# The residual's transposes move from TensorE to VectorE blocks placed by DMA

**Profile.** One profiled execution on the slowest core, in us unless ns is written; L12 is line 12 of the kernel. 1 busy time (PEld: TensorE's weight loads), 2 busy tenths in 40 slices (PEclk: granted clock), 3 DMA queues, 4 the chain that ended last, 5 costly groups with the idle time before them and its releaser, 6 DMA issues. The chain is left out here.

```text
span 5016.8 us, 71651 instructions
## 1 busy us (share of the span) xinstructions
PE 4542.3 (91%) x25891; PEld 3796.9 (76%) x25891; DVE 2745.3 (55%) x6577; ACT 2329.3 (46%) x3935; POOL 2249.0 (45%) x2403
## 2 busy tenths in 40 slices
PE   7779999988999589888999988399999999999999
PEld 6668877777666578666766677388888888888888
DVE  7666677767344763333333333566566656665665
ACT  5755557755111551000000000477777777777777
POOL 1577677766777467777777777500000000000000
PEclk9889999999999799999999999699999999999999
DMA  5579997787665278666766676300000000000000
GB/s 161 172 218 302 283 281 237 248 252 232 230 213 184 74 243 280 213 228 224 241 221 226 217 237 204 112 22 26 18 22 26 26 18 22 26 26 18 22 21 11
DMA packets 538312, 757.01 MB, mean 151 GB/s; under 512 B 166119, under 2 KB 429010, under 8 KB 531557
## 3 DMA queue, kind: packets, MB, share of 16 engines
q1 hardware_dynamic: 423120, 448.05, 27.3%
q0 software_dynamic: 107056, 290.75, 18.8%
q10 hardware_dynamic: 7781, 13.60, 0.7%
HBM read 614.57 MB, written 137.63 MB: 150 GB/s over the span
## 5 line engine op out<-in xcount | busy, mean ns | idle before, releaser
L1047 PE MATMUL pf<-work 128*128 128x288 f32 (+3 forms) x3528 | 1181.3, 472 | 77.8 <-DMA work<-front 77.5
L995 POOL DMA_INDIRECT wst<-h,src_col x1104 | 1069.6, 969 | 349.4 <-issue 324.7
L1047 PEld LDWEIGHTS pf<-work 128*128 128x128 f32 x3528 | 643.7, 195 | 355.6 <-issue 203.9
L1950 DVE TENSOR_TENSOR f_hl<-f_hf,f_hh 128x1024 fp32r<-128x1024 f32 (+1 forms) x400 | 479.6, 1199 | 692.9 <-ACT f_hf L1825 692.2
L1818 ACT ACTIVATE f_hh<-f_p,f_sh,f_sc 128x512 fp32r<-128x512 f32 (+1 forms) x800 | 571.6, 768 | 422.2 <-PE f_p L2046 420.7
L1177 ACT ACTIVATE ah<-agg 128x1024 fp32r<-128x1024 f32 (+1 forms) x50 | 51.9, 1037 | 1518.3 <-DVE agg L1316 1517.6
L1079 PEld LDWEIGHTS ps<-oh,wst 128*128 128x128 f32 x4416 | 566.8, 200 | 171.2 <-DMA wst<-h,src_col 87.6
L1079 PE MATMUL ps<-oh,wst 128*128 128x128 f32 x4416 | 593.3, 287 | 101.9 <-DMA wst<-h,src_col 100.8
L995 POOL DMA_INDIRECT f_xr<-h,src_col x550 | 533.7, 970 | 195.6 <-issue 160.3
L1209 DVE TENSOR_SCALAR oh<-lane,rel_col,ew_col 128x128 f32<-128x128 f32 x2198 | 616.2, 360 | 0.0
L995 POOL DMA_INDIRECT f_u<-h,src_col x544 | 524.8, 965 | 188.9 <-issue 160.6
(11 more groups left out here) (275 smaller groups left out, 7432.1 us busy)
## 6 DMA issues: line engine op xcount, KB each, us to landing
work<-h SPq DMA_DIRECT2D x216, 512.0 KB
work<-front SPq DMA_DIRECT2D x100, 576.0 KB
work<-front SPq DMA_DIRECT2D x50, 1024.0 KB
front<-agg SPq DMA_DIRECT2D x37, 1200.0 KB, 7.7
work<-front SPq DMA_DIRECT2D x50, 816.0 KB
front<-agg SPq DMA_DIRECT2D x25, 1600.0 KB, 9.2
wst<-h,src_col POOLq DMA_INDIRECT x1104
a_x<-in_x SPq DMA_DIRECT2D x24, 512.0 KB, 4.6
```

What stands on the lines that cost most here:

```text
L995: g.indirect_dma_start(G[t % R], None, h_dram[layer], bass.IndirectOffsetOnAxis(ap=src_col[:, col:col + 1], axis=0)).then_inc(ga[t % R], 16)
L1047: ins = g.matmul(pF[:, k, 0:count * w].rearrange("p (s c) -> p s c", c=w), HB[a % 2][0:r, n, k * P:(k + 1) * P], x, start=b == 0, stop=b = ...
L1950: g.tensor_tensor(hlo[l][q % 2][:, :, 0:nn], hf[l][:, :, 0:nn], hhi[l][q % 2][:, :, 0:nn].bitcast(fp32), ALU.subtract).then_inc(f_lo[l], 1)
```

**Old kernel.**

| what | value |
|---|---|
| median of 3 runs | 5017.94 us (5016.0 to 5019.45) |
| profiled execution, time and span | 5018.61 us, 5016.8 us |
| TensorE busy, whole span | 4542.3 us (91%) |
| VectorE, ScalarE, GpSimd busy | 55%, 46%, 45% |
| 4000 to 4077 us, one chunk and a bit: PE, DVE, ACT busy | 77.00, 47.09, 56.64 of 77.00 us |
| the same stretch: granted clock, DMA share | 1.00, 0.11 |
| transposes of `u`, L1999 | 196, from 3226.7 to 4926.5 us |
| one DMA issue on SyncE's queue at 4071 to 4145 us | 0.37 to 0.50 us |

**Computes.**

```python
def _hconv(x, src, dst, ew, w1, b1, w2, b2, g, b):
    h = jax.nn.relu(x @ w1 + b1)
    agg = jax.ops.segment_sum(ew[:, None] * h[src], dst, num_segments=x.shape[0])
    return jax.nn.relu(_bn(agg @ w2 + b2, g, b))
# _L0_gnn_ref, on _layernorm(x), two layers
    h = jax.nn.relu(_bn(_hconv(x, ...c1...), bn1_g, bn1_b))
    h = _bn(_hconv(h, ...c2...), bn2_g, bn2_b)
    return jax.nn.relu(h + residual)
# _L0_ffn_ref: 8 experts on every row, mixed by w = softmax(feat @ Wr + br)
    h = relu(_bn(x @ W1[e] + b1[e]));  h = relu(_bn(h @ W2[e] + b2[e]));  y = sum_e w[e] * (h @ Wo[e] + bo[e])
# reference, x is 12500 x 256, 200000 edges
    x = x + _L0_gnn_ref(_layernorm(x), ...)
    x = x + _L0_ffn_ref(_layernorm(x)[None], ...)[0]
```

**Patch.** For every chunk but the first, VectorE transposes `u` as 32 by 32 blocks into the staging tile of the weights, and SyncE issues 32 DMAs (4 by 4 blocks of partitions, 2 halves of the channels) that put the blocks in their places in the other half of that tile. VectorE then reads these rows from SBUF where it read PSUM. In `prep`, the residual moves from expert 2 to 1, the blocks come at 2, the DMAs at 3, and VectorE's row steps move from 3 to 4. TensorE waits for `f_ac` (the last use of `pm` by the chunk before) at the turn of `y` where it waited at the transposes.

```diff
@@ -147,7 +147,8 @@
         sc1, sh1 = sb(top, "sc1", [P, KC]), sb(top, "sh1", [P, KC])
         sc2, sh2 = sb(top, "sc2", [P, KC]), sb(top, "sh2", [P, KC])
         WB = 4
-        wst = [sb(top, f"wst{i}", [P, KC, C]) for i in range(WB)]
+        wst_all = sb(top, "wst", [P, WB * KC, C])
+        wst = [wst_all[:, i * KC:(i + 1) * KC, :] for i in range(WB)]
         xr = sb(top, "f_xr", [P, TPC, C])
         u = sb(top, "f_u", [P, KC, CH])
         names = ("W1", "W2", "Wo")
@@ -1694,6 +1695,15 @@
 
                 f_q, f_t, f_a, f_s = sem("f_q"), sem("f_t"), sem("f_a"), sem("f_s")
                 f_ag, f_lsd, f_nm = sem("f_ag"), sem("f_lsd"), sem("f_nm")
+
+
+                B = 32
+                blocks = wst_all[:, 0:TPC, :].rearrange("p j n -> p (j n)")
+                u_rows = wst_all[:, TPC:2 * TPC, :]
+                f_ur = sem("f_ur")
+
+                UR = 16 * KC * (P // B) ** 2
+                assert TPC * C == KC * CH and WB * KC == 2 * TPC
                 f_own = sem("f_own")
                 O_ST, O_RS, O_MX, O_SM, O_RC, OWN = 1, 2, 3, 4, 5, 5
                 f_yt, f_yh, f_yl = sem("f_yt"), sem("f_yh"), sem("f_yl")
@@ -1715,7 +1725,7 @@
                             return 0
                     if step in ("bias_turn", "bias"):
                         return c if c > 0 and e == {"bias_turn": 0, "bias": 1}[step] else None
-                    at = {"residual": 2, "rows": 3, "norm": 4, "turn": 5, "logits": 6, "gate": 7}[step]
+                    at = {"residual": 1, "blocks": 2, "rows": 4, "norm": 4, "turn": 5, "logits": 6, "gate": 7}[step]
                     return c + 1 if e == at and c + 1 < NCH else None
 
                 def weights_before(n, e):
@@ -1731,6 +1741,17 @@
                                 g.dma_start(xr[0:r, j:j + k, :], d).then_inc(f_xin, 16)
                             g.wait_ge(f_t, c)
                             g.dma_start(u[:, :, 0:nodes(c)], z_cols(c)).then_inc(f_uin, 16)
+
+                        def place_blocks(c):
+
+                            g.wait_ge(f_t, c + 1)
+                            g.wait_ge(f_a, c)
+                            for p in range(P // B):
+                                v = blocks[p * B:(p + 1) * B, :].rearrange("i (k j q n) -> i q j k n", k=KC, q=P // B, n=B)
+                                for q in range(P // B):
+                                    x = u_rows[q * B:(q + 1) * B, :, :].rearrange("i j (k p n) -> i p j k n", p=P // B, n=B)
+                                    for k in range(KC):
+                                        g.dma_start(x[:, p, :, k, :], v[:, q, :, k, :]).then_inc(f_ur, 16)
 
                         for i in range(EARLY + WB, NW):
                             load_weight(g, i)
@@ -1740,6 +1761,8 @@
                                 load_rows(1)
                             if i < NS and e == 1 and 0 < c < NCH - 1:
                                 load_rows(c + 1)
+                            if i < NS and e == 3 and c + 1 < NCH:
+                                place_blocks(c + 1)
                             c, e = divmod(i - 2, NX)
                             if i >= 2 and e == NX - 1:
                                 g.wait_ge(f_acc, i - 1)
@@ -1861,17 +1884,26 @@
                                     ins = g.tensor_scalar(X1[0:r, j, :], xr[0:r, j, :], ln1[0:r, c * TPC + j, 0:1], None,
                                                           ALU.subtract)
                                 ins.then_inc(f_cv, 1)
-                            g.wait_ge(f_t, c + 1)
+                            if c == 0:
+                                g.wait_ge(f_t, 1)
+                            else:
+                                g.wait_ge(f_ur, UR * c)
                             g.wait_ge(f_cv, c + 1)
                             for j, r in tiles(c):
                                 ins = g.scalar_tensor_tensor(X1[0:r, j, :], X1[0:r, j, :], ln1[0:r, c * TPC + j, 1:2],
-                                                             pm_rows[0:r, j, :], ALU.mult, ALU.add)
+                                                             (u_rows if c else pm_rows)[0:r, j, :], ALU.mult, ALU.add)
                             ins.then_inc(f_a, 1)
                             g.wait_ge(f_a, c + 1)
                             for j, k, r in groups(c):
                                 ins = g.scalar_tensor_tensor(X1[0:r, j:j + k, :], X1[0:r, j:j + k, :], 0.0, xr[0:r, j:j + k, :],
                                                              ALU.max, ALU.add)
                             ins.then_inc(f_s, 1)
+
+                        def turn_blocks(c):
+                            g.wait_ge(f_q, c + 1)
+                            if c == 1:
+                                g.wait_ge(f_wl, NW)
+                            g.transpose(blocks, u[:, :, :].rearrange("p k n -> p (k n)")).then_inc(f_t, 1)
 
                         def norm(c):
                             X1 = x1[c % 2]
@@ -1969,6 +2001,8 @@
                         for i in range(NS + 2):
                             if i < NS:
                                 hidden(0, i)
+                                if (c := prep(i, "blocks")) is not None:
+                                    turn_blocks(c)
                                 if (c := prep(i, "rows")) is not None:
                                     prep_rows(c)
                                 if (c := prep(i, "norm")) is not None:
@@ -1992,8 +2026,6 @@
                     def _(g):
                         def prep_rows(c):
                             g.wait_ge(f_q, c + 1)
-                            if c >= 1:
-                                g.wait_ge(f_ac, c)
                             for j, r in tiles(c):
                                 for k in range(KC):
                                     ins = g.transpose(pm_rows[0:r, j, k * P:(k + 1) * P], u[:, k, j * P:j * P + r], ident[:, :])
@@ -2001,6 +2033,8 @@
 
                         def turn(c):
                             g.wait_ge(f_nm, c + 1)
+                            if c >= 1:
+                                g.wait_ge(f_ac, c)
                             for j, r in tiles(c):
                                 for k in range(KC):
                                     ins = g.transpose(pm[:, k * CH + j * P:k * CH + j * P + r], y[0:r, j, k * P:(k + 1) * P],
@@ -2065,8 +2099,6 @@
                                     gates(0)
                                 if (c := prep(i, "bias")) == 0:
                                     bias(0)
-                                if (c := prep(i, "rows")) is not None:
-                                    prep_rows(c)
                                 if (c := prep(i, "turn")) is not None:
                                     turn(c)
                                 if (c := prep(i, "logits")) is not None and c > 0:
```

**Outcome.** Run time went up by 5.1%.

| | before | after |
|---|---|---|
| median | 5017.26 us | 5271.33 us (5262.51 to 5280.18) |
| ratio | 1 | 1.0509, 95% interval 1.0498 to 1.0521 |
| span of the profiled execution | 5016.8 us | 5269.3 us |
| expert stage from 3225 us on: length | 1791 us | 2044 us |
| TensorE busy in it, idle in it | 1767.5 us, 23.5 us | 1797.1 us, 246.9 us |

The change costs 254 us, and all of it is in the expert stage. TensorE is idle there for 223 us more. It is also busy for 30 us more, although 188 transposes left it.

The account below looks back on a forecast made before the run. TensorE was taken to bound the kernel where the change acts; per chunk -0.9 + 3.6 + 1.4 + 0.3 = 4.4 us, times 24 about 106 us, so 5124 us; predicted 5125 us, range 5070 to 5230.

Parts of the forecast that it names:

- the transposes leave TensorE: Expert stage, TensorE: the eight residual transposes of each chunk after the first leave the chain, 0.87 us, times 24: 21 us.
- gap from the rows ahead of the norm: Turn of y: VectorE's row steps, about 4.1 us, less 0.5 us slack, make TensorE newly wait about 3.6 us per chunk.
- low clock behind the gap: TensorE after each gap: granted clock of 0.52 for 3 us, as seen early in the stage, loses 1.4 us per gap.
- the DMAs land late: The 32 transfers of a chunk may be 0 to 4 us late, each microsecond adding to the gap; 0.3 us taken.
- VectorE's 32 by 32 transpose is free: On VectorE, the transpose of about 1.2 us, an estimate from other passes over 1024 columns, falls into idle time.
- slack of 0.5 us: ScalarE's second-layer evacuations end at 4081.65, and the W2 products needing that buffer begin after the turn, at 4082.10.
- the 32 transfers would take 12 to 16 us plus landing: SyncE's DMAs per chunk: 0.37 to 0.50 us per issue, against some 16.6 us before VectorE asks for them.
- The way to a faster kernel that was named: Engines drift apart enough to absorb the late norm, only the transposes' 21 us count: 4997 us; faster given 0.06.

**Why the prediction missed: direction and mechanism right, the landing mis-sized.**

The main cause of the measured 254 us is that TensorE, without a gap in this stage before, waits 9.2 us in each of 24 chunks for the normalized rows of the next one, and runs slower behind each gap. Two delays of nearly equal worth, 133 and 139 us with the clock behind them, make the gap. The placing DMAs land too late for VectorE: begun about 7 us earlier, with nothing of the computation left out (the store of the result was issued by GpSimd for it), they kept VectorE waiting for 2.3 us in all instead of 138.7, and the kernel took 5138.56 us instead of 5271.33. And VectorE's row steps stand in the same expert as the norm, ahead of it: with the DMAs left out the kernel took 5138.36 us, and with the row steps put back one expert as well, 4999.72 us, against 5017.26 us before the change. This last is called the kernel without a gap below; it leaves the placing out.

Step by step, per chunk:

| term | predicted | measured |
|---|---|---|
| the transposes leave TensorE | -0.9 us | -0.8 us (TensorE busy 1767.5 us before, 1747.9 us in the kernel without a gap) |
| gap from the rows ahead of the norm | +3.6 us | +3.5 us (84.8 us over 24, without the DMAs) |
| low clock behind the gap | +1.4 us | +2.1 us |
| the DMAs land late | +0.3 us | +5.8 us (138.7 us over 24) |
| sum, times 24 | 4.4 us, 106 us | 10.6 us, 254 us |

- **That TensorE is the bound and that VectorE's 32 by 32 transpose is free**: right. The transpose takes 1.24 us, and with the DMAs left out and the rows back in their old expert TensorE was busy for 1699.4 of 1700 us.
- **That the rows ahead of the norm hold up the square root, with it ScalarE's evacuations, and the turn**: right, with a gap of 3.5 us where 3.6 was expected. The prediction read its slack of 0.5 us from the evacuations, though. The wait that ends last is that of the turn for the normalized rows, whose own slack before was 0.6 us (ready at 4080.61, turn at 4081.23); in one chunk with the DMAs left out the evacuations ended at 4068.57, before the products behind the turn began at 4069.20. That both slacks are nearly the same is luck.
- **That the 32 transfers would take 12 to 16 us plus landing, and so come about in time**: this is the step that failed. It took 0.37 to 0.50 us per issue from loads that SyncE issues one or two at a time. The placing DMAs take 0.60 us each, 0.64 us from one start to the next, 32 in 22.06 us with two longer ones (1.65 and 0.76 us). The last lands 1.84 us after its issue began, and so 23.3 us after the first began, where VectorE needs the data after 16.7 us. With half the packets in each DMA the issue still took 0.60 us (5261.86 us), and with plain rectangles 0.59 us (5260.77 us), so packets, bytes and shape don't set it, and the number of DMAs is left, which no run varied. The price of lateness was stated rightly, each microsecond adding itself to the gap. But of 0 to 4 us late, 0.3 us was taken without a row for it, and the measured 5.8 us lie above the 4 as well. This term is 5.5 of the 6.2 us by which the sum fell short per chunk.
- **The clock**: a stretch at the low level behind each gap was foreseen, at the size of one early example. TensorE was busy for 1797.1 us in the stage, and for 1747.9 us in the kernel without a gap, which has the same products, so the lower clock cost 49.2 us, 2.1 us per gap. It is about the same with gaps of 3.5 us (TensorE busy 1799.6 us, 2.2 us per gap) as with 9.2 us: here it was paid once per gap, not per microsecond of it.
- **The way to a faster kernel that was named** (no gap opens, 4997 us) did not happen here, but its size was right: the kernel without a gap took 4999.72 us. No run has the whole computation without the gap. The early DMAs landed less than 1 us ahead of the row steps beside the norm; put back one expert, the row steps would ask some 9 us sooner (an estimate: a chunk of 71.8 us in the kernel before, over eight experts).

The Trainium skill, "DMA: Bandwidth & Descriptors", section "Why small descriptors are slow (HBM only)", says that transfers from SBUF to SBUF don't suffer from small packets as those with HBM do. By that rule the 128-byte packets would cost little here. The trace agrees: the DMA engines are busy for a share of 0.15 while 4096 of them move, and half as many change the time by under 10 us.

The same page of the Trainium skill, section "Anatomy of one DMA — SWDGE (gpsimd) path", table "Where the ~2 µs actually goes", puts a DMA's dispatch by the sequencer at some 50 ns. That is for DMAs issued by GpSimd, and these are issued by SyncE, where the trace has 600 ns of the queue for each. An estimate from the page's figure, 1.6 us for all 32, would have had the DMAs in time by far, and the measurement decides.

**What to carry to other kernels.**

When one operation is replaced by many small DMAs, count the issues first: multiply their number by the issue time of DMAs of that kind, and if no trace has a row of them, let the range reach to twice the nearest row (here 0.64 us from start to start stood against 0.37 to 0.50 us), since lateness is paid in full by an engine that runs without a gap. Then look at what stands behind the waiting step in each engine's program order: one position in the schedule (the rows beside the norm instead of one expert earlier) was worth 139 us here, measured with the DMAs left out, more than six times the 21 us that TensorE spent on the transposes. A gap cost more than its length here, since a stretch at the low clock followed it.

**What the runs showed of the hardware.**

- DMAs issued in a row on SyncE's queue between two places in SBUF took 0.59 to 0.60 us of issue each, with 128 packets of 128 bytes, with 64 of them, and with 32 packets of 512 bytes alike.
- Behind each gap of TensorE the clock's low level cost about 2.1 us, for gaps of 3.5 us and of 9.2 us alike on average. Single gaps differ: one of 10.17 us had a granted clock of 0.50 to 0.52 for 6 us behind it, one of 3.66 us had 0.50 for 3 us.
- Each placing DMA landed 1.8 us after its issue began (median), the last of a chunk too (1.84 us). With 0.64 us from start to start about three were under way at a time, and they did not delay one another.
